# Row statistics by Ln and Exp in place of square roots and reciprocals

### What does this kernel compute?

```python
xn = (x - mean(x)) / sqrt(var(x) + 1e-5)              # layer norm; x is (8, 2048, 1024)
s = attention(xn, qkv_w, qkv_b, out_w, out_b, alpha)  # 16 heads, decay bias -alpha*|i-j|
def ternary_linear(x, w):
    a = mean(abs(w)); wt = sign(w) * (abs(w) > 0.5 * a)
    rms = sqrt(sum(x*x)) / sqrt(d)
    return (x / (rms + 1e-8)) @ wt.T
g = silu(ternary_linear(gelu(ternary_linear(xn, w_up)), w_down))   # 1024 -> 4096 -> 1024
return x + s * g
```

### What was edited?

The square root and the reciprocal that gave rs become Ln and Exp(-0.5 ...) on ScalarE. rf is Exp(0.5 (Ln v - Ln(v + 1e-5))), 1e-8 added on VectorE, then Ln and Exp(-1 ...). The last Exp writes `rowbuf` itself, so the DMA `r_rfd` is gone. The tags `r_rs`, `r_t`, `r_u` and `r_rf` move to or are already in ScalarE's group `g_sc`; TensorE in D1 waits for `r_rf` where it waited for `r_rfd`. Four waits of ScalarE and VectorE on GpSimd's group are added, before the split of the V weights and before D1. A debugging exit that is never taken is left out of the diff. In D1 the wait still has the group's count of that point of the program as its value.

```diff
--- before.py
+++ after.py
@@ -33,13 +33,14 @@
              "nr_a", "nr_b", "wo_h", "wv_h", "c_h", "h_hi", "h_sq",
              "rfb_c", "rhb_c", "ws_abs", "wt_abs", "w_tcp", "ln_sq",
              "wq_h", "wk_h", "tr_1", "tr_2",
-             "r_m2", "r_sq", "r_w", "xn_hic", "b_v", "b_o", "bqs", "bks",
+             "r_m2", "r_sq", "r_w", "r_rs", "r_t", "r_rf", "r_u",
+             "xn_hic", "b_v", "b_o", "bqs", "bks",
              "rh_2"],
     "g_ve": ["con_v", "con_r", "al_n", "al_h2", "al_r", "al_l2", "mb_f",
              "mb_lo", "ab_z", "ab_h2", "ab_l", "ab_l2", "r6n", "r6z", "jr_1", "jr_l",
              "tr_3", "b_vv", "b_ov", "bqsv", "bksv",
-             "r_m", "r_e2", "r_var", "r_tz", "r_rs", "r_t", "r_u", "r_u1", "r_v8",
-             "r_rf", "xn_t1", "xn_f", "xn_lo", "wq_l", "wk_l", "q_l",
+             "r_m", "r_e2", "r_var", "r_tz", "r_u1", "r_v8",
+             "xn_t1", "xn_f", "xn_lo", "wq_l", "wk_l", "q_l",
              "k_l", "q_sq", "k_sq", "r6a", "qn_m", "kn_m", "c_m", "c_n", "nc_a", "nc_b", "at_a",
              "at_b", "pt_fix", "vh_1", "wv_sp", "wo_sp", "c_sp", "wt_g",
              "wt_m", "wsz", "ws_add", "w_th", "rh_1", "rh_3",
@@ -306,9 +307,9 @@
     c.wait(ve, "ab_l2")
     c.inc(ve.tensor_scalar_add(iota16[0:1, 0:T], scrA2[0:1, 0:T], 1e-5), "r_tz")
     c.wait(sc, "r_tz")
-    c.inc(sc.activation(scrA[0:1, 0:T], iota16[0:1, 0:T], AF.Sqrt), "r_sq")
-    c.wait(ve, "r_sq")
-    c.inc(ve.reciprocal(iota16[0:1, 0:T], scrA[0:1, 0:T]), "r_rs")
+    c.inc(sc.activation(scrA[0:1, 0:T], iota16[0:1, 0:T], AF.Ln), "r_sq")
+    c.wait(sc, "r_sq")
+    c.inc(sc.activation(iota16[0:1, 0:T], scrA[0:1, 0:T], AF.Exp, scale=-0.5), "r_rs")
 
     c.wait(te, "r_m2")
     c.wait(te, "r_e2")
@@ -320,27 +321,23 @@
         c.inc(te.matmul(ps[0:128, 2048 + j * 512:2048 + (j + 1) * 512], ones_row[0:1, 0:128],
                         iota16[0:1, j * 512:(j + 1) * 512], start=True, stop=True), "bc_r")
 
-    c.wait(ve, "r_rs")
-    c.inc(ve.tensor_scalar_add(scrA[0:1, 0:T], scrA2[0:1, 0:T], 1e-5), "r_t")
-    c.wait(ve, "r_t")
-    c.wait(ve, "bc_r", c.val("bc_r"))
-    c.inc(ve.reciprocal(iota16[0:1, 0:T], scrA[0:1, 0:T]), "r_u1")
-    c.wait(ve, "r_u1")
-    c.inc(ve.tensor_mul(scrA[0:1, 0:T], scrA2[0:1, 0:T], iota16[0:1, 0:T]), "r_u")
-    c.wait(sc, "r_u")
-    c.inc(sc.activation(scrA2[0:1, 0:T], scrA[0:1, 0:T], AF.Sqrt), "r_w")
+    c.wait(sc, "bc_r", c.val("bc_r"))
+    c.inc(sc.activation(iota16[0:1, 0:T], scrA2[0:1, 0:T], AF.Ln), "r_u")
+    c.wait(ve, "r_u")
+    c.inc(ve.tensor_sub(scrA2[0:1, 0:T], iota16[0:1, 0:T], scrA[0:1, 0:T]), "r_u1")
+    c.wait(sc, "r_u1")
+    c.inc(sc.activation(scrA[0:1, 0:T], scrA2[0:1, 0:T], AF.Exp, scale=0.5), "r_w")
     c.wait(ve, "r_w")
-    c.inc(ve.tensor_scalar_add(scrA[0:1, 0:T], scrA2[0:1, 0:T], 1e-8), "r_v8")
-    c.wait(ve, "r_v8")
-    c.inc(ve.reciprocal(scrA2[0:1, 0:T], scrA[0:1, 0:T]), "r_rf")
-    c.wait(gp, "r_rf")
-    c.wait(gp, "bc_m", c.val("bc_m"))
-    c.dinc(gp.dma_start(out=rowbuf[0:1, 0:T], in_=scrA2[0:1, 0:T]), "r_rfd")
+    c.inc(ve.tensor_scalar_add(scrA2[0:1, 0:T], scrA[0:1, 0:T], 1e-8), "r_v8")
+    c.wait(sc, "r_v8")
+    c.inc(sc.activation(scrA[0:1, 0:T], scrA2[0:1, 0:T], AF.Ln), "r_t")
+    c.wait(sc, "r_t")
+    c.wait(sc, "bc_m", c.val("bc_m"))
+    c.inc(sc.activation(rowbuf[0:1, 0:T], scrA[0:1, 0:T], AF.Exp, scale=-1.0), "r_rf")
 
     c.wait(ve, "bc_m")
     c.wait(ve, "bc_r")
-    c.wait(ve, "r_rf")
-    c.wait(ve, "r_rfd", c.val("r_rfd"))
+    c.wait(ve, "r_rf", c.val("r_rf"))
     for dc in range(DC):
         if dc >= 1:
             c.wait(ve, "xn_lo")
@@ -353,6 +350,16 @@
         c.inc(ve.tensor_sub(xn_lo[:, dc * T:(dc + 1) * T], scrA2[:, 0:T],
                             xn_hi[:, dc * T:(dc + 1) * T]), "xn_lo")
 
...
     c.wait(sy, "xn_lo")
     if stop_after == "A":
         _early_finish()
@@ -373,6 +380,8 @@
     c.wait(sc, "d_bv")
     split_row(v_hat[0:1, 0:D], bv_bf[0:1, 0:D], bv_bf[0:1, D:2 * D], "b_v")
 
+    c.wait(sc, "d_l6", c.val("d_l6"))
+    c.wait(ve, "d_l6", c.val("d_l6"))
     for dc in range(DC):
         c.wait(sy, "wv_sp")
         half = (dc % 2) * D
@@ -956,10 +965,12 @@
         c.inc(sy.dma_start(out=wt_up[:, ch * w8:(ch + 1) * w8],
                            in_=wup_t_scr[:, ch * w8:(ch + 1) * w8]), f"wtu{l}", 16)
     c.wait(te, "s_ev", c.val("s_ev"))
+    c.wait(sc, "s_w", c.val("s_w"))
+    c.wait(ve, "s_w", c.val("s_w"))
 
     for tb in range(TB):
         c.wait(te, "rfb_c", c.val("rfb_c"))
-        c.wait(te, "r_rfd")
+        c.wait(te, "r_rf", c.val("r_rf"))
         c.inc(te.matmul(ps[0:128, 6 * 512:7 * 512], ones_row[0:1, 0:128],
                         rowbuf[0:1, tb * 512:(tb + 1) * 512], start=True, stop=True), "rfb_m")
         c.wait(sc, "rfb_m")
```

More of the change, by code:

```diff
@@ L354, in build_program @@
                             xn_hi[:, dc * T:(dc + 1) * T]), "xn_lo")
+    if stop_after == "ADBG":
+        c.wait(gp, "r_rf", c.val("r_rf"))
+        c.wait(gp, "xn_lo", c.val("xn_lo"))
+        c.wait(gp, "sc_mm", c.val("sc_mm"))
+        c.dinc(gp.dma_start(out=out_hbm[0:1, 0:T], in_=rowbuf[0:1, 0:T]), "fin_o")
+        c.dinc(gp.dma_start(out=out_hbm[1:2, 0:T], in_=iota16[0:1, 0:T]), "fin_o")
+        c.dinc(gp.dma_start(out=out_hbm[2:3, 0:2048], in_=xn_hi[5:6, 0:2048]), "fin_o")
+        c.dinc(gp.dma_start(out=out_hbm[3:4, 0:2048], in_=xn_lo[5:6, 0:2048]), "fin_o")
+        c.wait(gp, "fin_o")
+        return nc
     c.wait(sy, "xn_lo")
```

### Where does the old version spend its time?

One profiled execution on the slowest core, in us unless ns is written; L12 is line 12 of the kernel. 1 busy time (PEld: TensorE's weight loads), 2 busy tenths in 40 slices (PEclk: granted clock), 3 DMA queues, 4 the chain that ended last, 5 costly groups with the idle time before them and its releaser, 6 DMA issues.

```text
span 5790.2 us, 42026 instructions; the slowest of 8 cores (5746.3 to 5790.2 us)
## 1 busy us (share of the span) xinstructions
PE 3838.8 (66%) x14494; PEld 1261.3 (22%) x14646; DVE 1071.7 (19%) x1461; ACT 1178.0 (20%) x1425; POOL 311.2 (5%) x581
## 2 busy tenths in 40 slices
PE   4077775766766767757667677375656565639779
PEld 0022221212211222212222222122212121213333
DVE  1611111111111112222222121110111111111111
ACT  1100231331322213313223132000222222210000
POOL 0000000000000000000000000000111111100000
PEclk9588787887877888868878888687889888977888
DMA  1000110110110001101111110112000000031331
GB/s 59 7 26 8 31 40 24 37 39 22 40 28 24 4 12 50 54 21 56 44 37 53 33 40 4 60 64 89 31 28 31 28 31 28 31 137 55 119 119 56
DMA packets 92214, 246.34 MB, mean 43 GB/s; under 512 B 17710, under 2 KB 17742, under 8 KB 84326
## 3 DMA queue, kind: packets, MB, share of 16 engines
q1 hardware_dynamic: 63366, 167.82, 9.3%
q0 software_dynamic: 28640, 75.82, 3.9%
HBM read 167.79 MB, written 75.50 MB: 42 GB/s over the span
## 4 chain that ended last, share of the span: by engine, by line
PE 64%; DVE 10%; DMA 10%; ACT 7%; issue 7%; SPq 1%; ACTq 0%; DVEq 0%; POOLq 0%; POOL 0%
PE ps L775 17%; PE ps L980 5%; PE ps L978 5%; PE ps L1084 4%; PE ps L1082 4%; PE ps L743 3%; PE ps L762 3%; DMA attn_scr<-pt 2%; PE ps L1003 2%; PE ps L541 2%; PE ps L543 2%; PE ps L744 2%; PE ps L745 2%; PE ps L539 2%; DVE pt L834 2%
## 5 line engine op out<-in xcount | busy, mean ns | idle before, releaser
L775 PE MATMUL ps<-pt,v_hat 128*65 128x512 f32 x2048 | 979.4, 625 | 0.0
L804 ACT ACTIVATE pt<-ps,negc 128x2048 f32<-128x2048 f32 x256 | 503.6, 1967 | 1118.6 <-PE ps L762 742.9
L980 PE MATMUL ps<-xn_lo,wt_up 128*128 128x512 bf16 x1024 | 452.9, 442 | 31.2 <-DMA wt_up<-wup_t_scr 25.0
L1084 PE MATMUL ps<-h_alo,wt_dn 128*128 128x512 bf16 x1024 | 419.2, 409 | 53.4 <-DMA h_alo<-h_scr_lo 50.4
L743 PE MATMUL ps<-q_hi,k_hi 64*128 64x512 bf16 x1024 | 220.2, 425 | 351.5 <-ACT pt L804 345.2
L1082 PE MATMUL ps<-h_ahi,wt_dn 128*128 128x512 bf16 x982 | 401.9, 409 | 74.5 <-DMA h_alo<-h_scr_lo 74.5
L978 PE MATMUL ps<-xn_hi,wt_up 128*128 128x512 bf16 x978 | 436.3, 446 | 2.0 <-ACT rfb L967 2.0
L1003 PE MATMUL ps<-h2b,ones_row 128*1 128x512 f32 x256 | 134.9, 608 | 402.0 <-ACT h2b L1000 402.0
L775 PEld LDWEIGHTS ps<-pt,v_hat 128*65 128x65 f32 x2048 | 275.5, 144 | 561.8 <-issue 561.8
L989 ACT ACTIVATE hful<-hpre 128x512 f32<-128x512 f32 x128 | 80.5, 629 | 819.9 <-DVE hpre L985 819.8
L985 DVE TENSOR_TENSOR hpre<-ps,rfb 128x512 f32<-128x512 f32 x128 | 88.6, 692 | 768.7 <-PE ps L980 768.7
(11 more groups left out here) (218 smaller groups left out, 3783.5 us busy)
## 6 DMA issues: line engine op xcount, KB each, us to landing
wstg<-wup_in SPq DMA_DIRECT2D x128, 256.0 KB, 2.6
wstg<-wdn_in SPq DMA_DIRECT2D x128, 256.0 KB, 2.6
h_scr_hi<-hhi POOLq DMA_DIRECT2D x128, 128.0 KB, 2.0
h_scr_lo<-hlo POOLq DMA_DIRECT2D x128, 128.0 KB, 2.0
h_ahi<-h_scr_hi SPq DMA_DIRECT2D x16, 1024.0 KB, 14.9
h_alo<-h_scr_lo SPq DMA_DIRECT2D x16, 1024.0 KB, 16.9
x_res<-x_in SPq DMA_DIRECT2D x8, 1024.0 KB, 16.7
attn_scr<-pt POOLq DMA_DIRECT2D x64, 128.0 KB, 2.2
```

Source lines behind the costliest of these rows:

```text
L775: c.inc(te.matmul(ps[0:65, b * 512:(b + 1) * 512], vrr[:, kc, h, 0:65], ptb[:, pcol:pcol + 512], start=(kc == 0), stop=(kc == KC - 1)), "p ...
L804: c.inc(sc.activation(ptb, ps[0:128, 0:2048], AF.Exp, bias=negc[:, 0:1]), "exp")
L980: c.inc(te.matmul(ps[0:128, b * 512:(b + 1) * 512], wt, xl, start=False, stop=(dc == DC - 1)), "up_mm" if dc == DC - 1 else "up_mm0")
L1084: c.inc(te.matmul(ps[0:128, b * 512:(b + 1) * 512], wt, hl, start=False, stop=(hc == HC - 1)), "dn_mm" if hc == HC - 1 else "dn_mm0")
```

### How long did it take before?

| | before |
|---|---|
| time, median of 3 runs | 5831.85 us (5756.37 to 5840.57) |
| profiled execution, its own time | 5791.83 us |
| span of the profiled core 0 | 5790.2 us |
| shortest span of the eight cores (core 5) | 5746.3 us |
| granted clock, core 0 and core 5 | 0.814 and 0.822 |
| TensorE busy | 3838.8 us (66%) |
| VectorE busy | 1071.7 us (19%) |
| ScalarE busy | 1178.0 us (20%) |
| chain that ended last | PE 64%, DVE 10%, DMA 10%, ACT 7%, issue 7% |

### What was expected?

It took TensorE to bound most of the span, but to idle in stage A; 34.6 us there plus 18.6 us at block waits gave 53 us (0.9%), hence 5765 us, range 5705 to 5815 us.

### Faster or slower?

The kernel now needs 0.79% less time.

| | before | after |
|---|---|---|
| median of all runs | 5810.51 us (31 runs, 5754.96 to 5903.17) | 5718.81 us (30 runs, 5701.52 to 5872.9) |
| ratio of the undisturbed runs | | 0.9921, 95% interval 0.9892 to 0.995 |
| profiled execution, its own time | 5791.83 us | 5759.05 us |
| cores of the profiled execution | 5746.3 to 5790.2 us | 5687.3 to 5756.8 us |

The kernel is 0.8% faster, within 2%. The fastest runs, 5754.96 and 5701.52 us, are 53.4 us apart; 0.79% of 5810 us is 46 us. In some runs of either kernel a die is granted less TensorE clock than usual, as in the profiled run after, and takes longer; the ratio is taken from runs in which no die lagged by much, called undisturbed here.

The account below looks back on a forecast made before the run.

Parts of the forecast that it names:

- Stage A: Token statistics before the normalisation: the serial stretch of 64.6 us on VectorE and ScalarE shrinks to 30.0 us, saving 34.6 us.
- No table load among Ln and Exp: Statistics chain: Ln and Exp ran after one table load at the kernel's start, so no load was expected among them.
- Carried to the end: After the statistics: everything behind them moves forward by the 34.6 us saved there.
- The block wait: New up-projection blocks: TensorE waits for ScalarE's group, not GpSimd's, saving 6.2 us three times, 18.6 us.
- The first block gives nothing: First up-projection block: the load of the weights ends last, so nothing is won there.
- The added waits cost nothing: Added waits on GpSimd's group: they find their DMAs long landed.
- The clock as the way to a slower end: TensorE's granted clock: idling less and granted 0.02 less loses about 110 us, takes back both gains, ends near 5870 us.

### Why was the prediction right?

**Main cause.** The kernel became 0.8% faster (ratio 0.9921, interval 0.9892 to 0.995; fastest runs 5754.96 and 5701.52 us) because two serial stretches, in which TensorE had nothing to do, became shorter: the statistics of stage A by 34.5 us and the three block changes of the up-projection together by 17.3 us, 51.8 us in all. A third gain of 1.1 us, which I had not forecast, came from a table load that fell away ahead of attention. Core 5 before and core 0 after, both undisturbed (granted clock 0.822 and 0.824), ended 52.1 us apart (5746.3 and 5694.2 us); as cores of one die lie up to 16 us apart, that this meets the sum so closely is in part luck. I forecast 53 us less, 5765 us within 5705 to 5815; measured were 5718.81 us in the median.

**Stage A, forecast 34.6 us: right.** The start of the normalisation moved from 197.3 to 162.8 us on those two cores. Three reciprocals of a 1 x 2048 row at 12.94 us each left the path, with a table load of 1.28 us and 2.4 us for a DMA, and four more activations of 1.91 us came onto it. The forecast priced the stretch after the change at 30.0 us; it took 30.0 us, from 135.61 to 165.62. With only the first statistic changed, which takes one reciprocal away, the start moved by 11.3 us. The Trainium skill, "ScalarE: Activation LUTs", section "Step-by-step: what each stage is for", says that all functions cost the same per element; the trace agrees, as Square, Sqrt, Ln and Exp of that row all took 1.91 us.

**No table load among Ln and Exp: right.** The kernel before loaded a table at its start (1.28 us) and then ran Exp and Ln; after the change no load stands between 126 and 240 us, and the one of 1.28 us before the square root is gone. When only the first statistic was changed, that load moved to the later square root, at 169.13 us. The Trainium skill, "ScalarE: Activation LUTs", section "Table sets: the hidden batching unit", names a set that holds both exp and ln; the trace agrees. I followed the tables only to the end of the statistics, and so missed one more: without a square root in between, the first Exp ahead of attention needs no load either. TensorE waits for that Exp, and its idle time there fell from 23.99 to 22.92 us.

**Carried to the end: right.** With the new statistics alone and the old block wait, the first block's square root came 35 to 37 us earlier and the end 36 to 41 us (die medians 5711.4 and 5716.4 us, before 5752.4). Nothing downstream took it back.

**The block wait, forecast 18.6 us: right, sized 1.3 us too high.** I reckoned 6.2 us for each block, from the end of the square root to where TensorE went on. But TensorE resumes 0.26 us after that end (4247.40, 4247.66), so its idle time fell from 9.1 to 3.1 us at the first change and from 27.2 to 9.6 us over the three, and three blocks went from 863.9 to 846.6 us. With this wait alone changed, the blocks took 846.6 to 847.5 us on every core; with the statistics alone changed they took 864.5 to 869.9 us. One detail behind the number was wrong in my reading, though not in its effect: the new wait on ScalarE's group is not what holds TensorE, since an older wait on the same group stands in front of it. With the new wait reduced to stage A's own count, the blocks stayed at 846.6 to 849.9 us. What gave the gain is that TensorE waits no more for GpSimd's group.

**The first block gives nothing: right.** There the load of the weights ends last; from the end of the output projection to the first block's square root it took 328.7 us, before 327.4. Only the waiting changed its name: TensorE's idle time before the first matmul is put down to the load of `wt_up` with 51.05 us, where it was 23.66 us for the stores of `s_scr` and 25.09 us for the load, around one small broadcast.

**The added waits cost nothing: right.** The split of the V weights behind one pair of them began 34.3 us earlier, as much as the normalisation, and the first block behind the other pair lost no more than the 1.3 us just told. They are there because TensorE's old wait had also covered the reuse of memory; no run leaves them out.

**The clock as the way to a slower end: it happened in single runs of both kernels, and did not take back the gains.** I had said that a kernel that idles less could be granted 0.02 less and end near 5870 us. In the profiled run after, the V projection of core 4 ran at a granted clock of 0.79 and took 261 us, where core 0 had 0.89 and 234 us; in the profiled run before, the down-projection of core 0 had 0.81 and took 638 us, where core 5 had 0.88 and 600 us. Both kernels meet such dips. With the new statistics alone all eight cores had 0.99 to 1.00 in the V projection's matmuls. Whether the earlier start makes a dip in that stage likelier is not settled: 2 of the 24 cores profiled with the new statistics had one, and none of the 24 profiled with a later start had one as deep. Of 31 runs before 19 took over 20 us more than the fastest, of 30 after 15. This spread is also why the size of the difference depends on how it is taken: 92 us between the medians, 46 us by the ratio, 53 us between the fastest runs; the traces bear out the last.

**The predicted time.** The difference was forecast well, but I set it off from 5818 us (5765 and 53) and called that the middle of the times before. The three times known then had their middle at 5798.5 us and their median at 5831.85 us, so 5818 lies between the two and comes from neither. Thirty runs have their median at 5718.81 us, inside the range and near its lower end. A median depends on how many of the runs met a dip of the clock, so that it fell inside says less than the 53 us do.

### What carries over to other kernels?

A reciprocal on VectorE is ten times as long as an addition of the same row (12.94 and 1.22 us). On a serial path of one-partition rows, a square root and reciprocal as Ln and Exp on ScalarE are worth it if that path is what TensorE waits for, as here; no run tried the edit off such a path. A function that leaves a path can take two table loads with it, its own and the one that brings the old table back, so follow the tables to their next use. A wait on a semaphore that many tags share waits for the group's last entry, so read for each such wait which entry that is: here a read of a row written some 4,000 us earlier waited for the reciprocal and store of another row. When a wait is moved to another group, look for what the old one had silently ordered too, and for an older wait that already stands on the new group.

### What did the runs show of the hardware?

The row's instructions cost by their free length, not by partitions: the subtraction of 1 x 2048 took 2.29 us and that of 128 x 2048 2.30 us, and ScalarE's activations of 1 x 2048 and of 128 x 2048 both took 1.91 us. Loading a table took 1.28 us each time, and where ScalarE had been idle before it, the activation followed at once (load at 535.09, Exp at 536.39 us). The Trainium skill, "VectorE: DVE Perf Modes", section "First, the fixed hardware budget", says that the reciprocal is an iterative divide in the pipe; the trace agrees that it is no ordinary operation, with 12.94 us for 2048 elements and 3.34 us for 512, 6.3 and 6.5 ns each. A pause of TensorE that was 6 us shorter did not spare it the low clock: after either pause its first matmuls of 512 columns came 0.43 us apart and the later ones 0.22 us, which is half and full speed.
